# Attention scores from bfloat16 parts in 64-row blocks, entry 0 laid out by TensorE, half-entry shifts, FFN halves

### What is the reference?

```python
# scores, per head of 8 channels
dot = jnp.einsum('bhdt,bhds->bhts', q, k) / math.sqrt(HEAD_DIM)
mask = target_mask[:, :, :, None] * source_mask[:, :, None, :]
dot = mask * dot - (1.0 - mask) * NEG
amap = jax.nn.softmax(dot, axis=-1) * mask
out = jnp.einsum('bhts,bhds->bhdt', amap, v)
...
# the whole block
x = x + jnp.tanh(g_xattn[0]) * xattn(_layernorm(x), ctx, mask, mask, Wq, bq, Wk, bk, Wv, bv)
x = x + jnp.tanh(g_ffn[0]) * ffn(_layernorm(x), W1, W2)
# ffn: rows of the input quantised to 8 bits, weights to -1, 0, 1
h = jax.nn.silu(_bitlinear(x, W1))
return _bitlinear(h, W2)
```

### What does the change do?

A score is now made of six bfloat16 products (three parts per operand), so a head has 48 rows of parts and 16 of masks and shifts: a block of 64 rows, two heads side by side. Entry 0's parts are put into blocks by TensorE matmuls with 0/1 matrices and copied out by ScalarE and VectorE; all others go there by DMA, 24 transfers for the parts of a pair. The max matmuls run 8 slots ahead; the shift is split into three parts by GpSimd and goes in half entries. FFN up, tanh, silu and maximum run in halves through the banks of the max matmuls; FFN events come at later slots. Weight clipping moves from VectorE to GpSimd.

```diff
+SEGMENTS = ((0, 0), (0, 1), (1, 0), (1, 1), (2, 0), (0, 2))
+PARTS = 3
+HALF = 64
+MASK_ROW = HD * len(SEGMENTS)
+SHIFT_ROW = MASK_ROW + 2
+AUG = HALF - MASK_ROW
...
+    SLOTS = B * U
+    AHEAD = 8
...
+        PE_ENTRY = {"shift0": 5 - AHEAD, "shift1": 9 - AHEAD, "att": 10, "back": 12, "y_turn": 18, "up0": 19, "up1": 21,
+                    "h_turn": 28, "down": 32}
+        DVE_ENTRY = {"att": 11, "back": 13, "y_max": 16, "silu0": 20, "silu1": 22, "h_max0": 23, "h_max1": 24, "down": 33}
+        POOL_ENTRY = {"nm0": 4 - AHEAD, "nm1": 8 - AHEAD, "y": 13, "y_quant": 16, "h_quant": 24}
+        PE_PAIR = {"k": -10, "q": -9}
+        DVE_PAIR = {"stats": -14}
...
+        V_PE, V_DVE = -7, -6
+        W_AT = {"w_total": -3, "w_round1": 0, "w_round2": 1, "w_clip": 3, "w_turn1": 9, "w_turn2": 11}
...
+        def at_rows(o, b, h):
+            i = h % 2
+            return rows[HALF * i:HALF * (i + 1), b // 2 % 2, h // 2, o, (b % 2) * T:(b % 2 + 1) * T]
...
-        def at_rows(rows, b, h):
-            return rows[32 * (h % 4):32 * (h % 4) + 32, b // 2, h // 4, (b % 2) * T:(b % 2 + 1) * T]
...
+                if g == 0:
+                    sp.wait_ge(S["qk_low"], 2 * p + 2 - o)
+                cols = pair_cols(p)
+                for i in range(2):
+                    sp.dma_start(rows[HALF * i + HD * g:HALF * i + HD * (g + 1), p % 2, :, o, cols],
+                                 parts[HALF * i:HALF * (i + 1), o, SEGMENTS[g][o], cols]).then_inc(qk_rows[p], 16)
+
+            def shift_rows(b, half):
+                sp.wait_ge(S["mix_out"], mix_at[(f"shift{half}", b)] + 1)
+                for i in range(2):
+                    dst = rows[HALF * i + SHIFT_ROW:HALF * i + SHIFT_ROW + PARTS, b // 2 % 2, UQ * half:UQ * (half + 1), 0,
+                               (b % 2) * T:(b % 2 + 1) * T]
+                    sp.dma_start(dst, negm[i * NM // 2:(i + 1) * NM // 2, half, :]).then_inc(S["shift_in"], 16)
...
+            for g, by in enumerate(SEGMENTS):
+                for o in (1, 0):
+                    dst = copies[:, o, by[o], :, :].rearrange("p u (i r) -> p i u r", i=2)[:, :, :, HD * g:HD * (g + 1)]
+                    nc.gpsimd.tensor_copy(dst, identb[:].rearrange("p (i d u) -> p i u d", i=2, d=HD)).then_inc(S["copies_set"], 1)
...
+            nc.gpsimd.tensor_scalar(aug[:, 1, rest], mrow[:, rest], aug_by[:, 0:1], aug_by[:, 1:2],
+                                    ALU.mult, ALU.add).then_inc(S["aug_set"], 1)
+            nc.gpsimd.tensor_scalar(aug[:, 0, rest], mrow[:, rest], aug_by[:, 2:3], 0.0, ALU.mult, ALU.add).then_inc(S["aug_set"], 1)
...
+            def qk_rest(o, p):
+                cols = pair_cols(p)
+                pool.wait_ge(S["qk_hi"], 2 * p + 2 - o)
+                nc.gpsimd.tensor_tensor(qk[:, o, cols], qk[:, o, cols], parts[:, o, 0, cols], ALU.subtract).then_inc(S["qk_rest"], 1)
...
+            def qk_low(o, p):
+                cols = pair_cols(p)
+                pool.wait_ge(S["qk_mid"], 2 * p + 2 - o)
...
+                link(nc.gpsimd.tensor_tensor(rest4, src4, to[0], ALU.subtract))
+                link(nc.gpsimd.tensor_copy(to[1], rest4))
+                nc.gpsimd.tensor_tensor(to[2], rest4, to[1], ALU.subtract).then_inc(S["nm_ready"], 1)
...
+            def clip_weights():
+                for w in range(2):
+                    pool.wait_ge(S["w_rounded"], w + 1)
+                    nc.gpsimd.tensor_scalar(w_q[w][:], w_q[w][:], ROUND + 1.0, ROUND - 1.0, ALU.min, ALU.max).then_inc(S["w_quant"], 1)
...
+            def first_part(o, k):
+                act.wait_ge(S["first_rest" if k else "first_qk"], 2 - o)
+                nc.scalar.activation(parts[:, o, k, 0:T], qk[:, o, 0:T], ACT.Copy).then_inc(S["first_mid" if k else "first_hi"], 1)
...
+            def block_copy(u):
+                act.wait_ge(S["copied"], u + 1)
+                nc.scalar.activation(rows[:, 0, u, :, 0:T], exp_bank[u % 4].rearrange("p (o t) -> p o t", o=2),
+                                     ACT.Copy).then_inc(S["copied_act"], 1)
...
-            def silu_max(b):
-
-                at = exp_at[("up", b)]
...
-                nc.vector.scalar_tensor_tensor(out=hb[:], in0=hb[:], scalar=1.0, in1=ps_exp[:, at % 2, :],
-                                               op0=ALU.add, op1=ALU.mult).then_inc(S["up_out"], 1)
-                dve.wait_ge(S["up_out"], b + 1)
-                nc.vector.tensor_reduce(hs[:, b, 0:1], hb[:], AX_X, ALU.max, apply_absolute_value=True).then_inc(S["h_max"], 1)
...
+            def silu(b, half):
+                at, o = vec_at[(f"up{half}", b)], 512 * half
+                dve.wait_ge(S["tanh_done"], 2 * b + half + 1)
+                nc.vector.scalar_tensor_tensor(out=hb[:, o:o + 512], in0=hb[:, o:o + 512], scalar=1.0, in1=ps_max[:, at % VEC, :],
+                                               op0=ALU.add, op1=ALU.mult).then_inc(S["vec_out"], 1)
...
+            def h_max(b, half):
+                dve.wait_ge(S["vec_out"], vec_end[(f"up{half}", b)] + 1)
+                nc.vector.tensor_reduce(hs[:, b, 5 * half:5 * half + 1], hb[:, 512 * half:512 * (half + 1)], AX_X, ALU.max,
+                                        apply_absolute_value=True).then_inc(S["h_max"], 1)
...
+            def copy_block(u):
+
+                bank = exp_bank[u % 4]
...
+                for o in (0, 1):
+                    to = bank[:, o * T:(o + 1) * T]
+                    for k in range(PARTS):
+                        nc.tensor.matmul(to, copies[:, o, k, u, :], parts[:, o, k, 0:T], start=(k == 0), stop=False)
+                    ins = nc.tensor.matmul(to, aug_sel[:], aug[:, o, 0:T], start=False, stop=True)
+                ins.then_inc(S["copied"], 1)
...
-            def up(b):
-                bank = take_exp(("up", b))
+            def up(b, half):
+                bank = take_vec((f"up{half}", b))
+                if b == 0:
+                    pe.wait_ge(S["w_copied"], 2)
                 pe.wait_ge(S["mix_out"], mix_at[("y_turn", b)] + 1)
-                for o in range(0, FF, 512):
-                    for k in range(DC):
-                        ins = nc.tensor.matmul(bank[:, o:o + 512], yT[:, k * 128:(k + 1) * 128],
-                                               w1T[:, k, o:o + 512], start=(k == 0), stop=(k == DC - 1))
-                ins.then_inc(S["exp_full"], 1)
+                for k in range(DC):
+                    ins = nc.tensor.matmul(bank[:], yT[:, k * 128:(k + 1) * 128],
+                                           w1T[:, k, 512 * half:512 * (half + 1)], start=(k == 0), stop=(k == DC - 1))
+                ins.then_inc(S["vec_full"], 1)
...
             for s in range(-AHEAD, LAST):
-
                 if 0 <= s < SLOTS:
-                    to_exp = exp_bank(s)
-                if s + AHEAD < SLOTS:
-                    max_ready(s + AHEAD)
-                    to_max = [max_bank(s + AHEAD, 0), max_bank(s + AHEAD, 1)]
-                for c in range(DC):
-                    if 0 <= s < SLOTS:
+                    if s % UQ == 0:
+                        pe.wait_ge(S["shift_in"], 32 * (s // UQ + 1))
+                    to_exp = take_exp(("exp", s))
+                    for c in range(DC):
                         exp_scores(to_exp, s, 0, c)
                         exp_scores(to_exp, s, 1, c)
-                    if s + AHEAD < SLOTS:
+                if s + AHEAD < SLOTS:
+                    scores_ready(s + AHEAD)
+                    to_max = [take_vec(("max", 2 * (s + AHEAD) + hh)) for hh in range(2)]
+                    for c in range(DC):
                         max_scores(to_max[0], s + AHEAD, 0, c)
                         max_scores(to_max[1], s + AHEAD, 1, c)
...
```

More of the change, by code:

```diff
@@ L37, in gated_block @@
     V_LEN = 2 * DC * H * VH
-    O_COLS = (HP + 1) * HD
+    O_COLS = (U + 1) * HD
+    UQ = U // 2
+    NM = 2 * PARTS * UQ
     with ExitStack() as ctx:
@@ L129, in gated_block @@
         S = {n: sem(n) for n in names}
-        ld_c = [sem(f"ctx_in{p}") for p in range(PAIRS)]
+        ld_c = [sem(f"ctx_in{b}") for b in range(B)]
         qk_rows = [sem(f"qk_rows_in{p}") for p in range(PAIRS)]
[L132 to L141, removed]
@@ new lines, in of_pair, with of_weights, of_v, pe_events @@
+        def of_pair(table, s):
+            return [(w, p) for p in range(1, PAIRS) for w, at in table.items() if s == max(2 * U * p - AHEAD + at, 1 - AHEAD)]
+        def of_weights(s):
+            return [(w, 0) for w, at in W_AT.items() if s == at]
+        def of_v(at, first, s):
+            return [("v", p) for p in range(PAIRS) if s == (2 * U * p + at if p else first)]
+        def pe_events(s):
+            return of_weights(s) + of_pair(PE_PAIR, s) + of_v(V_PE, -1, s) + of_entry(PE_ENTRY, s)
@@ L194, in _ @@
+            sp.dma_start(x_sb[:, 2:4, :], x[2:4].rearrange("b c t -> c b t")).then_inc(S["ld_x2"], 16)
             load_mask(2, B, S["ld_mask_rest"])
             sp.dma_start(x_sb[:, 4:B, :], x[4:B].rearrange("b c t -> c b t")).then_inc(S["ld_x_rest"], 16)
```

(164 more changed lines are left out.)

618 lines of the change are left out of this document (313 added, 305 removed).

### What does the profiler show before the change?

How to read it: one execution, slowest core, us unless ns; L and a number is a source line. 1 busy time by engine, 2 the same in 40 slices (tenths; PEclk the granted TensorE clock), 3 DMA queues, 4 the chain that set the end, 5 groups by cost and what they waited for, 6 DMA issues and landing times.

```text
span 278.8 us, 4807 instructions
## 1 busy us (share of the span) xinstructions
PE 207.9 (75%) x1900; PEld 116.0 (42%) x1908; DVE 138.3 (50%) x255; ACT 113.8 (41%) x136; POOL 99.7 (36%) x154
## 2 busy tenths in 40 slices
PE   0397789677878977785798879879869989945304
PEld 0144464344455543543354436445535535515102
DVE  3223553345457575776737577666766322232130
ACT  0133002551574546444454635536454566531011
POOL 4029992600004522556263232223413403512530
PEclk9998555555799999999989979988997999995555
DMA  4990000200000050010005000000000020000000
GB/s 132 320 344 1 0 15 24 54 16 0 2 2 5 21 59 2 0 18 1 2 19 61 1 2 0 5 0 2 6 0 2 23 76 0 21 0 0 19 0 19
DMA packets 7744, 8.89 MB, mean 32 GB/s; under 512 B 1544, under 2 KB 6296, under 8 KB 7720
## 3 DMA queue, kind: packets, MB, share of 16 engines
q1 hardware_dynamic: 4828, 5.91, 8.5%
q10 hardware_dynamic: 2896, 2.69, 2.8%
HBM read 5.65 MB, written 1.05 MB: 24 GB/s over the span
## 4 chain that ended last, share of the span: by engine, by line
PE 61%; DVE 17%; ACT 6%; POOL 6%; issue 5%; DMA 3%; ACTq 1%; POOLq 0%; DVEq 0%
PE ps_exp L797 23%; PE ps_max L788 10%; DVE nmx L601 8%; PE ps_pv L815 7%; DVE hb L646 3%; PE ps_max L826 3%; PE ps_max L873 3%; PE ps_exp L857 3%; DMA bias<-in_L_xattn_bq 3%; ACT probs L459 2%; PE ps_exp L865 2%; PE ps_max L702 2%; PE ps_exp L700 2%; PE ps_exp L720 2%; PE ps_exp L698 1%
## 5 line engine op out<-in xcount | busy, mean ns | idle before, releaser
L601 DVE TENSOR_REDUCE nmx<-ps_max 128x2 f32<-128x512 f32 x128 | 82.5, 687 | 70.8 <-PE ps_max L788 70.3
L459 ACT ACTIVATE probs<-ps_exp 128x1024 f32<-128x1024 f32 x64 | 65.6, 1025 | 74.3 <-PE ps_exp L797 74.3
L797 PE MATMUL ps_exp<-q,k 32*128 32x256 f32 x512 | 78.8, 427 | 21.3 <-DVE hb L646 10.6
L788 PE MATMUL ps_max<-k,q 32*128 32x256 f32 x512 | 89.1, 473 | 6.3 <-DVE nmx L601 6.3
L797 PEld LDWEIGHTS ps_exp<-q,k 32*128 32x128 f32 x512 | 48.5, 199 | 45.3 <-issue 24.9
L788 PEld LDWEIGHTS ps_max<-k,q 32*128 32x128 f32 x512 | 53.4, 222 | 16.5 <-DVE nmx L601 9.9
L815 PE MATMUL ps_pv<-probs,v_aug 128*32 128x256 f32 x512 | 43.0, 410 | 0.0
L259 POOL TENSOR_SCALAR rstd<-mv 128x1 f32<-128x1 f32 (+1 forms) x12 | 2.7, 229 | 71.1 <-DVE mv L520 37.1
L815 PEld LDWEIGHTS ps_pv<-probs,v_aug 128*32 128x32 f32 x512 | 10.4, 110 | 22.4 <-issue 21.8
L646 DVE SCALAR_TENSOR_TENSOR hb<-hb,ps_exp 128x1024 f32<-128x1024 f32 x8 | 9.7, 1215 | 18.7 <-ACT hb L497 18.7
L353 POOL TENSOR_SCALAR hs<-hs,ys 128x1 f32<-128x1 f32 x8 | 2.4, 300 | 45.9 <-DVE hs L649 45.9
(11 more groups left out here) (119 smaller groups left out, 237.4 us busy)
## 6 DMA issues: line engine op xcount, KB each, us to landing
w_nat<-in_L_ffn_W ACTq DMA_DIRECT2D x2, 1024.0 KB, 10.4
out<-x_sb SPq DMA_DIRECT2D x8, 128.0 KB, 1.8
mask_b<-in_mask_Bx1x_fk SPq DMA_DIRECT2D x1, 768.0 KB, 7.4
k<-qk SPq DMA_DIRECT2D x12, 64.0 KB
q<-qk SPq DMA_DIRECT2D x12, 64.0 KB
c_sb<-in_ctx ACTq DMA_DIRECT2D x2, 256.0 KB, 6.3
x_sb<-in_x SPq DMA_DIRECT2D x2, 256.0 KB, 4.5
x_sb<-in_x SPq DMA_DIRECT2D x1, 512.0 KB, 8.4
```

The costliest lines, as they stand in the source:

```text
L459: nc.scalar.activation(probs[:, s % PROBS, :], ps_exp[:, exp_at[("exp", s)] % 2, :], ACT.Exp).then_inc(S["exp_done"], 1)
L601: nc.vector.tensor_reduce(nmx[:, b % 2, :, h % 4 * QH + h // 4], ps_max[:, at % VEC, :].rearrange("t (c s) -> t c s", c=2), AX_X, ALU.max, ...
L788: ins = nc.tensor.matmul(bank[:, c * T:(c + 1) * T], at_rows(q4, b, h)[:, c * 128:(c + 1) * 128], at_rows(k4, b, h), start=True, stop=True)
L797: ins = nc.tensor.matmul(bank[:, o:o + T], at_rows(k4, b, h)[:, c * 128:(c + 1) * 128], at_rows(q4, b, h), start=True, stop=True)
```

### How long did it take before?

| what | value |
|---|---|
| time, median of 3 runs | 280.47 us (278.37 to 281.14) |
| span of the profiled execution | 278.8 us |
| TensorE busy / VectorE busy / ScalarE busy / GpSimd busy | 207.9 / 138.3 / 113.8 / 99.7 us |
| granted TensorE clock, 20 to 40 us and 40 to 60 us | 0.65 and 0.50 |
| granted clock, 100 to 140 us / 140 to 180 us / 250 to 279 us | 0.98 / 0.93 / 0.52 |
| chain that ended last, by engine | PE 61%, DVE 17%, ACT 6%, POOL 6%, issue 5%, DMA 3% |

### What was predicted before the run?

TensorE was taken to set the pace in the slots, with VectorE next once score matmuls shorten. Head 48, slots 157 and tail 35 sum to 240 us, plus 3 for weight-clipping stalls: 243 us, between 228 and 260.

### Did it help?

Run time went up by 17.4%.

The kernel takes 329.2 us after the change and 279.9 us before it: ratio 1.174, 95% interval 1.166 to 1.183, so 49 us slower. The prediction was 243 us, between 228 and 260. Times here are medians of all executions of a kernel, ratios compare only those within 1.5% of its fastest.

A forecast was written before the change was run, and what follows sets the result against it.

The forecast's parts named there:

- The step that a slot comes down from 2.8 to 2.45 us: In the 64 slots: shorter bfloat16 score matmuls bring each slot to 2.45 us, together 157 us, 23 less.
- the 0.5 us forecast: In each slot: bfloat16 score matmuls take an estimated half of the float32 time, some 0.5 us less per slot.
- The floor of 2.1 us: In the slots: VectorE comes next, about 14 us per entry, its maxima alone 11, so no slot under about 2.1 us.
- The waits for banks and the added work on GpSimd: In the slots: these keep a slot above the limit of about 2.1 us; 2.45 us taken.
- The rival, a low clock: In the slots: lighter matmuls idle TensorE; half the slots at about 3.1 us average gives 285 us; slower by over 1%: 0.05.
- The gain that was forecast: In the 64 slots: 157 us in all at 2.45 us each, 23 us less than before.
- The head: Up to the first exp matmul: 13 slots of maxima become 8, so it starts at 48 us, 16 less.
- The tail: After the slots, 34 us before: gains by the halves of silu, loses by later FFN offsets, 35 us expected.

### Why was the prediction wrong?

**The main cause of the measured outcome** is waiting of TensorE for the shift (minus the maximum, which the exp matmuls need) and for the blocks of parts, because both now stand in in-order queues behind other work, with a slot or two of slack. The changed kernel took 329.2 us against 279.9, and TensorE waited 57 us for the two. With GpSimd's split of the shift merely put ahead of the quantising in the same slot it took 308.1; with the shift's transfers also moved from SyncE's queue to ScalarE's, 296.1: 33 of the 49 us, with all of the work still there. With the whole path of the shift left out it took 292.7, and with the block transfers of pairs 2 and 3 left out too, 281.4. Those two runs leave out the paths' work along with their waits, so how the last 16 us divide, between the two paths and between work and waits, isn't shown.

**The step that a slot comes down from 2.8 to 2.45 us because the score matmuls get shorter failed, at the waits and not at the matmuls.** A slot's max and exp matmuls had run side by side, four in flight, in 1.14 us at full clock; they now take 0.61 us, so the 0.5 us forecast was right. But the price of the slot was taken from busy times, of TensorE and then of VectorE, and the chain through the slot was not walked. The change puts GpSimd between VectorE's maxima and TensorE's transposes, with one slot of slack between split and transposes; the diff showed that the split and the quantising of the FFN's y and h fall in the same slot number modulo eight, and that GpSimd takes them in the order of entries, oldest first. This hand-over alone cost 27.8 us of TensorE's waits. The slots took 3.6 us each. The floor of 2.1 us given for a slot doesn't follow from its own numbers either: VectorE's 14 us per entry are 1.75 us per slot.

**The waits for banks and the added work on GpSimd were priced at 0.35 us per slot together (2.45 over the floor of 2.1), and the block transfers at nothing.** Before the change a pair had 8 transfers of q and k rows and 3 fixed ones; after, 24 of parts and 4 of fixed rows at 0.65 us of issue, 18 us, on SyncE's queue, which also stood still for each shift. TensorE waited 17.8 us for blocks and 11.2 us for shift transfers. SyncE was not among the engines whose load was counted. The Trainium skill, "DMA: Bandwidth & Descriptors", section "Issuing engines are not separate DMA queues", says that issuing on several engines saves only the sequencer's time, usually small beside the transfer. Here one issue was indeed short, 0.6 to 0.8 us beside 1.9 to 4.1 us until a shift's transfer landed, but the issues stood in one queue by the dozen, and moving 32 small transfers to another engine's queue brought 12 us.

**The rival, a low clock, was seen but misjudged as a cause.** The granted clock did fall, to 0.67 from 58 to 291 us (0.94 in the slots before), a mix of the levels of 1.2 and 2.4 GHz. The attending matmuls, which the change leaves as they were, took 54 us in the slots where they had taken 42, and TensorE's busy time there stayed at 152 us (151 before) in spite of the shorter score matmuls. I had taken the low clock for the effect of lighter matmuls and the strongest way to a slower kernel. The runs say that it came mostly with the stalls: spare matmuls inside the waits lifted it from 0.64 to 0.78 between 140 and 260 us and saved only 6 us, and with shift and late blocks left out it was 0.80 without any spare work. What it would be worth with no waits at all was not tried.

**The gain that was forecast isn't there even without those waits.** With shift path and late blocks left out the kernel took 281.4 us, not the 250 or so that 64 slots of 2.45 us would give. Part of the rest is the halving of the FFN's up and silu: each half holds one of the three banks through which the maxima go, from TensorE over tanh on ScalarE to VectorE, and TensorE waited 12.7 us there. With up and silu put back whole on top of the two omissions it took 272.0 us. The prediction counted the halves as a small gain in the tail and saw no cost in the slots. In the profiled execution of that last run (265.9 us, its fastest) the exponentials span 173 us against the 157 forecast, and 11.4 of the 16 us between are one wait for the blocks of pair 1; without it a slot took about 2.5 us, near the 2.45 forecast, but with the shift's work gone and one part of the change undone. The first exponential came at 56.8 us. What makes the other executions up to 9 us slower stays open.

**The head was 10 us longer than said:** first exp matmul at 58.3 us, not 48. ScalarE had copied the first shift by 50.4 us, but 24 block transfers of entry 1 were issued ahead of it in the same queue, from 39.6 to 55.5 us. With the shift's transfers on ScalarE's queue the first exp matmul came at 54.6 us, and without any shift at 53.8, so the queue accounts for about four of the ten us; the other six were not traced to a cause. The tail agreed: 35.6 us from the last exponential's start to the end, 35 said; whether its two terms, a gain by the halves and a loss by the later offsets, came as said was not looked at.

### What carries over to other kernels?

When an engine that stood outside a loop-carried chain is put into it, read its whole queue at that slot, not its busy share: an in-order queue delays a 1 us step by all that is ahead of it, and events that coincide modulo the period coincide every time. Count issues per queue as work too (number times issue time against the time until the last of them is needed), SyncE included. Busy times of two kinds of instruction that run side by side can't be added. Before a busy time is turned into a price per slot, walk the slot from producer to consumer and count how many slots of slack each hand-over has.

### What of the hardware was not expected

The issue of a transfer inside SBUF held SyncE's queue for a time that did not follow its size: at the median 0.61 us for blocks of 32 and 64 KB, 0.65 for the fixed rows, most of them 128 KB, and 0.74 for the shift's 6 KB. So 28 in a row are some 18 us before the last can land. And behind 16 block transfers of 64 KB a shift's transfer took 4.12 us to land (DMA share 0.53 in that stretch), where it took 1.87 us at the end of the head (DMA share 0.08).

Halving the time of the score matmuls did not lower TensorE's busy time in the slots at all (152 against 151 us); the lower clock is a good part of the reason: at the lower level of the clock four max matmuls took 0.61 us instead of 0.39, eight attend instructions 1.01 instead of 0.57. The Trainium skill, "TensorE: Matmul & The Clock Gate", section "A second HAM failure mode: psum-queue depth-cycling", tells of a kernel whose TensorE idles briefly between groups of matmuls as it goes through its banks, so that the clock swings between two levels. The trace agrees on the swing: granted clock 0.53 to 0.77 in the stretches from 60 to 290 us. That going through the banks drives it here no run shows; here it was the filling of long waits that lifted the clock, from 0.64 to 0.78.
